# g1 inside the splits of the frames, three products of ones, Wo over all partitions, four low parts of W on GpSimd

## The edit

- `x_scale` and its staging tile are gone. ScalarE writes the high parts from the turned frames in four instructions of 128 columns to a call, with g1 as the activation's scale per partition; VectorE writes the low parts in four `scalar_tensor_tensor` (frames times g1, less the high part).
- Three products of ones instead of one, and the low part of W's step 7 goes from VectorE to GpSimd.
- Wo is loaded in four DMAs over all 128 partitions, one for each head of a group, instead of four over 32 partitions; each half is split as soon as its two are there.
- The calls of all five lists stand in another order.

```diff
-POOL_W = (1, 3, 5)
-WARM_UPS = 1
+POOL_W = (1, 3, 5, 7)
+WARM_UPS = 3
...
+        def turned_block(j, k):
+            t, m = TILES[j]
+            return x_bank[j][k // HALF][:, k % HALF * P:k % HALF * P + m], slice(t, t + m)
...
             def load_wo():
                 sp.wait_ge(wqkv_lo_s, WQKV_PIECES)
-                for g in range(GROUPS):
-                    sp.dma_start(wo_raw[quadrant(g)], Wo[g * P:(g + 1) * P].rearrange("(e d) n -> d e n", d=HEAD)).then_inc(wo_here[g], 16)
+                by_head = Wo.rearrange("(g e d) n -> e g d n", e=PER, d=HEAD)
+                for e in range(PER):
+                    sp.dma_start(wo_raw[:, e, :], by_head[e]).then_inc(wo_here[e], 16)
...
 # the DMA list
+            load_rows(1)
             load_b()
-            load_rows(1)
             load_w(2)
-            load_tables()
+            load_w(3)
             load_rows(2)
-            load_w(3)
             load_w(4)
             load_gates()
+            load_tables()
             load_wqkv(0)
+            load_unit(0)
+            load_unit(1)
             load_wqkv(1)
             load_wqkv(2)
-            load_unit(0)
-            load_unit(1)
...
 # x_turn(1, 0) and (2, 1), x_product: the banks are free with the low parts, not with the scaling
-                    pe.wait_ge(x_scaled, 1)
+                    pe.wait_ge(x_lo_s, HALF)
-                    pe.wait_ge(x_scaled, 3)
+                    pe.wait_ge(x_lo_s, KX + HALF)
-                pe.wait_ge(x_lo_s, 2 * j + k // HALF + 1)
+                pe.wait_ge(x_lo_s, KX * j + k + 1)
...
 # TensorE's list
             spread_row(0)
+            x_turn(1, 0)
             spread_row(1)
             x_product(0, 0)
-            x_turn(1, 0)
+            x_product(0, 1)
             x_turn(1, 1)
-            x_product(0, 1)
+            x_product(0, 2)
+            x_product(1, 0)
+            x_product(0, 3)
+            x_turn(2, 0)
             fold_turn(0)
-            x_product(0, 2)
-            x_turn(2, 0)
             x_turn(2, 1)
-            x_product(0, 3)
-            x_product(1, 0)
-            x_product(1, 1)
             x_product(0, 4)
...
             x_product(2, 6)
+            unit_product(0)
             fold_turn(2)
             h_turn(0)
             x_product(2, 7)
+            unit_product(1)
             y_fold(2)
             project(0, 0)
+            h_turn(1)
             project(0, 1)
-            h_turn(1)
-            unit_product(0)
-            unit_product(1)
...
             def x_high(j, i):
-                act.wait_ge(x_scaled, 2 * j + i + 1)
-                nc.scalar.activation(x_half(x_hi, j, i), scaled_half(j, i), ACT.Copy).then_inc(x_hi_s, 1)
+                act.wait_ge(columns_here, 16)
+                act.wait_ge(x_turned, 2 * j + i + 1)
+                for k in range(i * HALF, (i + 1) * HALF):
+                    src, at = turned_block(j, k)
+                    mm = nc.scalar.activation(x_hi[:, k, at], src, ACT.Copy, scale=extra[:, k, 0:1])
+                mm.then_inc(x_hi_s, 1)
...
 # ScalarE's list
             load_columns()
             load_qkv_bias()
+            ident_high()
             load_row_vectors()
+            extra_high()
+            x_high(0, 0)
             bias_high()
-            extra_high()
             w_high(0)
-            x_high(0, 0)
             x_high(0, 1)
+            w_high(1)
             b_high()
-            w_high(1)
-            rows_evacuate()
+            x_high(1, 0)
             w_high(2)
             w_high(3)
-            x_high(1, 0)
-            x_high(1, 1)
             w_high(4)
             w_high(5)
+            x_high(1, 1)
+            rows_evacuate()
             w_high(6)
-            coef_high(0)
+            gate_tanhs()
             w_high(7)
...
-            def x_scale(j, i):
-                ...
-                nc.vector.tensor_tensor(scaled_half(j, i), src, g1, ALU.mult).then_inc(x_scaled, 1)
             def x_low(j, i):
                 dve.wait_ge(x_hi_s, 2 * j + i + 1)
-                split_low(x_half(x_lo, j, i), scaled_half(j, i), x_half(x_hi, j, i)).then_inc(x_lo_s, 1)
+                for k in range(i * HALF, (i + 1) * HALF):
+                    src, at = turned_block(j, k)
+                    nc.vector.scalar_tensor_tensor(out=x_lo[:, k, at], in0=src, scalar=extra[:, k, 0:1],
+                                                   in1=x_hi[:, k, at].bitcast(F32), op0=ALU.mult, op1=ALU.subtract).then_inc(x_lo_s, 1)
```

More of the change, by code:

```diff
@@ L164, in audio_tower @@
         probT = sb("probT", [P, 2, HEADS, Q])
-        x_staged = probT[:].rearrange("p i a q -> p i (a q)")
         row_max, row_sum, row_inv = sb("row_max", [P, 2, HEADS]), sb("row_sum", [P, 2, HEADS]), sb("row_inv", [P, 2, HEADS])
@@ L189, in audio_tower @@
             "columns_here", "gates_here", "rows_here", "bo_here", "qkv_bias_here", "tables_here", "out_stored"))
-        x_turned, x_scaled, x_hi_s, x_lo_s = map(sem, ("x_turned", "x_scaled", "x_hi_s", "x_lo_s"))
+        x_turned, x_hi_s, x_lo_s = map(sem, ("x_turned", "x_hi_s", "x_lo_s"))
         extra_hi_s, extra_lo_s, w_hi_s, y_acc = map(sem, ("extra_hi_s", "extra_lo_s", "w_hi_s", "y_acc"))
@@ L348, in _ @@
             load_unit(3)
+            load_output_bias()
             load_unit(4)
-            load_output_bias()
+            load_unit(5)
             slot_values(0)
             slot_values(1)
-            load_unit(5)
-            load_unit(6)
             slot_values(2)
             slot_values(3)
+            load_unit(6)
             load_unit(7)
@@ L418, in x_product @@
                     pe.wait_ge(rows_out, 1)
-                elif j == 1:
-                    pe.wait_ge(x_scaled, 2)
-                pe.wait_ge(x_lo_s, 2 * j + k // HALF + 1)
+                pe.wait_ge(x_lo_s, KX * j + k + 1)
                 w_split(pe, k)
@@ L465, in project @@
                     pe.wait_ge(bias_on_set, 1)
-                    pe.wait_ge(x_scaled, 2 * NT - 1)
+                    pe.wait_ge(x_lo_s, NT * KX - HALF)
                 elif j == 1:
@@ L588, in unit_product @@
                 if u == 0:
-                    pe.wait_ge(x_scaled, 2 * NT)
+                    pe.wait_ge(x_lo_s, NT * KX)
                 elif u >= 2:
@@ L625, in _ @@
             x_product(0, 7)
+            x_product(1, 1)
             x_product(1, 2)
@@ L629, in _ @@
             y_fold(0)
+            fold_turn(1)
             x_product(1, 4)
+            turn_angles()
             x_product(1, 5)
-            turn_angles()
-            fold_turn(1)
             x_product(1, 6)
             x_product(1, 7)
-            turn_f_bias()
             y_fold(1)
@@ L642, in _ @@
             x_product(2, 5)
+            turn_f_bias()
             x_product(2, 6)
+            unit_product(0)
             fold_turn(2)
@@ L660, in _ @@
             project(2, 0)
+            project(2, 1)
+            k_turn(2)
             q_turn(1)
-            project(2, 1)
+            unit_product(2)
             scores(1)
-            k_turn(2)
-            unit_product(2)
             q_turn(2)
             unit_product(3)
+            scores(2)
             values(0)
-            scores(2)
             scores(3)
+            unit_product(4)
             values(1)
-            unit_product(4)
             unit_product(5)
@@ L678, in _ @@
             wo_tile(1)
+            f_turn(0)
             wo_tile(2)
-            f_turn(0)
             unit_product(7)
@@ L810, in wo_high @@
             def wo_high(i):
-                for g in range(GROUPS):
-                    act.wait_ge(wo_here[g], 16)
+                for e in range(PER // 2 * i, PER // 2 * (i + 1)):
+                    act.wait_ge(wo_here[e], 16)
                 act.wait_ge(y_acc, NT)
@@ L860, in _ @@
             x_high(2, 1)
-            ident_high()
+            coef_high(0)
+            sums_high()
             wqkv_high(0)
-            sums_high()
             coef_high(1)
+            angles_evacuate()
+            unit_tanhs(0, 0)
+            unit_tanhs(0, 1)
             f_bias_high()
-            angles_evacuate()
+            unit_tanhs(1, 0)
+            unit_tanhs(1, 1)
             wqkv_high(1)
-            gate_tanhs()
-            wqkv_high(2)
             h_normalise(0)
@@ L872, in _ @@
             h_high(0)
[L873 to L876, removed]
+            wqkv_high(2)
+            wf_high(0)
             h_normalise(1)
+            h_high(1)
             unit_tanhs(2, 0)
+            mask_high()
             values_out(0)
-            h_high(1)
             wo_high(0)
-            wf_high(0)
+            unit_tanhs(2, 1)
+            queries_out(0)
             h_normalise(2)
-            queries_out(0)
-            mask_high()
+            h_high(2)
             values_out(1)
-            h_high(2)
-            unit_tanhs(2, 1)
             unit_tanhs(3, 0)
@@ L892, in _ @@
             exponentials(0)
+            values_out(2)
             queries_out(1)
-            values_out(2)
```

(109 more changed lines are left out.)

## What the kernel has to compute

```python
h = x[:, :368].reshape(128, 23, 1024)                # 16 frames of 64 to a token
h = layer_norm(layer_norm(h, g1, b1) @ W + b, g2, b2)     # 1024 -> 512, eps 1e-6
a = norm(h)                                          # eps 1e-5
Q, K, V = rope(a @ Wq + bq), rope(a @ Wk + bk), a @ Wv + bv   # 16 query heads of 32, 4 key groups
h = h + softmax(mask(Q K^T / sqrt(32))) V @ Wo + bo  # causal, inside the 23 tokens
w = ((sigmoid(pweight) - sigmoid(nweight)) * (exps * sigmoid(mask_weight))).sum(-1) * scale
h = h + norm(h) @ w.T + bias                         # bias: pbias, nbias, bexps rounded to 4 bits
```

## Where the time went without the edit

| what | value |
|---|---|
| time, median of 3 runs | 94.21 us (93.21 to 95.1) |
| the profiled execution, its own time | 93.32 us |
| its span, slowest core | 91.4 us (cores 88.5 to 91.4) |
| TensorE matmul, busy | 81.1 us, 89% |
| VectorE / ScalarE / GpSimd, busy | 68.9 (75%) / 49.7 (54%) / 30.0 us (33%) |
| DMA | 16.03 MB, mean 175 GB/s |
| w_low on VectorE, 128x512, mean | 842 ns |
| w_low on GpSimd, 128x512, mean | 1290 ns |
| TensorE idle ahead of the first turn, for the DMA of the frames | 3.6 us |

### One profiled run, no edit

The page is one execution under the profiler, slowest core; times in us unless marked ns, Lnnn a source line. Parts: engine busy times, 40 slices in busy tenths (PEclk is TensorE's granted clock), DMA queues, the critical chain, the costliest instruction groups (busy, mean ns, idle before and its releaser), DMA issues.

```text
span 91.4 us, 2033 instructions; the slowest of 8 cores (88.5 to 91.4 us)
## 1 busy us (share of the span) xinstructions
PE 81.1 (89%) x708; PEld 60.1 (66%) x708; DVE 68.9 (75%) x163; ACT 49.7 (54%) x80; POOL 30.0 (33%) x60
## 2 busy tenths in 40 slices
PE   5317999998999997999996899999998999899980
PEld 2016548875667864995994699557573787578970
DVE  0016999899899999998895998788988755946330
ACT  0503846898508238965059993959693833832000
POOL 6700253250873542043350304502079702100000
PEclk9999999999999999999999999999999999999999
DMA  2799899970989739259999915859239000002041
GB/s 25 193 228 212 241 325 318 278 243 12 278 262 366 247 50 320 89 104 247 229 308 274 316 56 162 309 98 329 71 110 371 4 0 0 0 0 79 29 172 57
DMA packets 13718, 16.03 MB, mean 175 GB/s; under 512 B 1079, under 2 KB 11431, under 8 KB 13708
## 3 DMA queue, kind: packets, MB, share of 16 engines
q1 hardware_dynamic: 13416, 15.87, 59.2%
q10 hardware_dynamic: 292, 0.03, 0.3%
HBM read 14.96 MB, written 0.75 MB: 172 GB/s over the span
## 4 chain that ended last, share of the span: by engine, by line
PE 53%; DVE 21%; ACT 9%; DMA 8%; issue 4%; POOL 1%; ACTq 0%; DVEq 0%; POOLq 0%
DMA qkv_bias<-in_qkv_bias 8%; PE s_bank L368 5%; PE s_bank L370 5%; PE s_bank L369 5%; PE wide L370 5%; PE wide L369 5%; PE wide L368 5%; DVE stats L1070 4%; PE unit_bank L595 4%; DVE wqkv_lo L1128 4%; PE wide L388 4%; PE s_bank L525 3%; ACT norm L704 2%; DVE h L1206 2%; PE wide L541 2%
## 5 line engine op out<-in xcount | busy, mean ns | idle before, releaser
L368 PE MATMUL s_bank<-weights,acts 128*128 128x512 f32 (+1 forms) x24 | 11.0, 458 | 0.2 <-DVE weights L1128 0.2
L370 PE MATMUL s_bank<-weights,acts 128*128 128x512 f32 (+1 forms) x24 | 9.7, 404 | 0.0
L369 PE MATMUL s_bank<-weights,acts 128*128 128x512 f32 (+1 forms) x24 | 9.7, 403 | 0.0
L368 PE MATMUL wide<-weights,acts 128*128 128x512 f32 (+2 forms) x24 | 8.6, 360 | 0.0
L370 PE MATMUL wide<-weights,acts 128*128 128x512 f32 (+2 forms) x24 | 8.6, 357 | 0.0
L369 PE MATMUL wide<-weights,acts 128*128 128x512 f32 (+2 forms) x24 | 8.5, 356 | 0.0
L949 POOL TENSOR_TENSOR q_stage<-row_stage,with_sin 128x256 f32<-128x256 f32 (+1 forms) x6 | 4.4, 736 | 11.4 <-DVE with_sin L1254 11.4
L369 PE MATMUL wide<-wqkv_lo,hT_hi 128*128 128x384 f32 (+1 forms) x24 | 8.1, 337 | 0.0
L370 PE MATMUL wide<-wqkv_hi,hT_lo 128*128 128x384 f32 (+1 forms) x24 | 8.1, 337 | 0.0
L368 PE MATMUL wide<-wqkv_hi,hT_hi 128*128 128x384 f32 (+1 forms) x24 | 8.1, 336 | 0.0
L1070 DVE BATCH_NORM_STATS2 stats<-row_stage 128x6 f32<-128x512 f32 (+1 forms) x6 | 3.8, 678 | 4.2 <-DMA row_stage<-in_x_rows 4.2
(11 more groups left out here) (180 smaller groups left out, 217.3 us busy)
## 6 DMA issues: line engine op xcount, KB each, us to landing
unit_stage<-in_ffn_units SPq DMA_DIRECT2D x2, 1024.0 KB, 9.4
q_stage<-in_ffn_units SPq DMA_DIRECT2D x2, 1024.0 KB, 8.2
row_stage<-in_ffn_units SPq DMA_DIRECT2D x2, 1024.0 KB, 5.9
w_stage<-in_ffn_units SPq DMA_DIRECT2D x2, 1024.0 KB, 7.7
w_stage<-in_W SPq DMA_DIRECT2D x3, 512.0 KB, 11.4
w_stage<-in_Wqkv SPq DMA_DIRECT2D x3, 512.0 KB, 5.2
row_stage<-in_x_rows SPq DMA_DIRECT2D x2, 512.0 KB, 8.3
w_stage<-in_Wo SPq DMA_DIRECT2D x4, 256.0 KB, 5.9
```

Source lines behind the costliest of these rows:

```text
L368: nc.tensor.matmul(bank, lh, rh, start=first, stop=False)
L369: nc.tensor.matmul(bank, lh, rl, start=False, stop=False)
L370: return nc.tensor.matmul(bank, ll, rh, start=False, stop=last)
```

## Forecast, written ahead of the run

The prediction took TensorE, busy for 89% of the span, to bound the kernel. From 94.2 us it took 0.6 us for the lead at 23 us and 1.0 us for later gaps: 92.6 us, range 90.6 to 94.6 us.

## Measured

Run time went up by 17.0%.

The changed kernel takes 111.5 us (median, 109.75 to 111.81) against 93.98 us, 1.170 times the time before (95% interval 1.155 to 1.185). The profiled execution took 109.75 us; its slowest core has a span of 108.0 us. Its page: busy time by engine, then the span in 40 slices of 2.7 us (busy tenths of TensorE, its granted clock, the DMA engines' share).

What follows compares the result with a forecast made beforehand.

Steps and rivals of the forecast that it cites:

- bad case: Ahead of `x_product(0,0)`: row vectors land 2 us late, hold TensorE, nothing is regained, 96.2 us; slower by over 2%: 0.11.
- Three products of ones lift the clock, 2.4 us: Before the spread rows: the clock rises early, saving 1.8 us on the spreads and 0.6 us on three products.
- Most of it is lost at 16 to 20 us, since the evacuation of the spread rows holds `fold_turn(0)`: At 16 to 20 us: spread rows out near 18.5 us, so `fold_turn(0)` holds TensorE for 2 to 3 us.
- VectorE is relieved by 3 us: On VectorE: fewer scalings and a low part less, more small splits, 3 us net, off the path while TensorE is full.
- TensorE is 0 to 1 us ahead at 23 us: At 23 us: `x_product(0,7)` ends near 22.3 us against 22.98 us, with one more product still to do.
- term of 0.6 us: The gain up to 23 us as entered in the sum, taken off 94.2 us.
- Later gaps, 2.5 us in all, close by 1 us: After 23 us: TensorE's gaps, some 2.5 us, shrink by about 1 us through relieved VectorE and `unit_product(0)` as filler.

## Looking back

### Why the prediction was wrong

The forecast was 92.6 us, a gain of 1.6 us, with at most 96.2 us as the bad case; 111.5 us were measured, 1.170 times the time before.

**The main cause is the list of DMA loads, in two parts.** First, each DMA of the new load of Wo has a source of four strided blocks of 32 rows: from 43 to 47 us the DMA engines' share is two tenths and the rate mostly near 100 GB/s, against nine tenths and some 200 GB/s and more before. With the rows of Wo laid together and all else as changed, the share is near nine tenths again and a quarter of Wo lands in 3.6 us. Put into the kernel before by itself, this load makes it 1.065 times as long (1.051 to 1.079). The Trainium skill, "DMA: Bandwidth & Descriptors", section "Why a DMA increments its semaphore by 16 and not by 1", says that a DMA is dealt to the largest number of engines up to 16 that divides the slowest dimension of both of its sides; for 4 blocks and 128 partitions that is 4 engines. By that rule the share would be a quarter, an estimate, and the trace agrees with its two tenths. Second, the load of unit 6, the seventh of the eight 1 MB loads of the last stage's weights, stands behind 18 small copies whose issue holds the queue for 16.83 us, where nine stood before, and is issued at 73.01 us instead of 59.42 us. That load alone, moved behind the other nine copies in the kernel before, makes it 1.053 times as long (1.043 to 1.064). With both repaired the changed kernel takes 96.19 us, 1.024 times the time before (1.014 to 1.035); with unit 6 alone moved back 102.49 us (one run), with Wo's rows alone laid together 104.63 us (one run), with the old load of Wo alone put back 102.91 us. What makes up the last 2.4% was not isolated.

**The clock multiplies each gap.** After 48 us TensorE stands for 4.1, 2.1 and 3.2 us, some 9.4 us beside a loss of 16.6 us in span; the kernel before has no gap over 0.9 us there. Behind each of these gaps the granted clock falls to 0.5, the lower of the two levels (1.2 GHz), and the same products are further apart. TensorE's timeline of the changed kernel:

```profile
52.55 0.66 PE L453 MATMUL turn_bank<-ident,norm 128*128 128x128 f32 x4 [4.11 <-ACT norm L701]
...
55.28 0.52 PE L367 MATMUL wide<-wqkv_hi,hT_hi 128*128 128x384 f32 x1
55.60 0.52 PE L368 MATMUL wide<-wqkv_lo,hT_hi 128*128 128x384 f32 x1
...
57.02 0.33 PE L367 MATMUL wide<-wqkv_hi,hT_hi 128*128 128x384 f32 x1
57.19 0.34 PE L368 MATMUL wide<-wqkv_lo,hT_hi 128*128 128x384 f32 x1
```

They start 0.32 us apart until 56.5 us, then 0.17 us. In the forecast a gap cost its own length only.

**The steps of the forecast, one by one.**

- "Three products of ones lift the clock, 2.4 us": the mechanism was right. A spread row took 1.02 us where two took 3.62 us, and on the slowest core the first product with W started at 10.68 us instead of 12.05 us. But the kernel before started it at 9.21 to 12.15 us on its eight cores and the changed one at 10.65 to 11.32 us, so only the late cores gained at this place. How much of that the whole kernel kept was not measured by itself.
- "Most of it is lost at 16 to 20 us, since the evacuation of the spread rows holds `fold_turn(0)`" (the turn of the tokens' mean and deviation): the loss was there, the cause was another. The evacuation began at 15.25 us, W's steps 4 and 5 were there at 13.20 us and not near 15.5 us as estimated, and `fold_turn(0)` waited for nothing. On the slowest core TensorE stood from 13 to 15.12 us ahead of `x_product(0,2)`, which waited for VectorE's `w_low(2)`, the low part of W's step 2, done only at 14.87 us, and ran at the lower clock from 16 to 19 us. VectorE was held by GpSimd there, as the last section shows.
- "VectorE is relieved by 3 us": mis-sized. Its busy time fell from 68.9 to 68.6 us. Four small splits take 1.12 us where a scaling and a large split took 0.68 + 0.69 us, so six calls give back about 1.5 us, and the low part that moved to GpSimd another 0.7 us; other calls took most of that again. ScalarE pays for it: four high parts take 1.14 us where one took 0.61 us, and its busy time rose from 49.7 to 53.6 us.
- "TensorE is 0 to 1 us ahead at 23 us": too high on the slowest core. `x_product(0,7)` ended 0.18 us earlier, but one more product was still to do, as the forecast itself had noted; with it TensorE was 0.5 us behind (`x_product(1,2)` started at 23.52 us against 22.98 us). The forecast's term of 0.6 us was not there. The six cores without the long gap at 13 us started that product at 20.6 to 21.4 us, the eight cores before at 21.0 to 23.1 us.
- "Later gaps, 2.5 us in all, close by 1 us": this is the step that failed. They grew instead, to the 9.4 us above. The step was argued from VectorE's load and a filler product. The lines moved in the DMA list behind the loads of W, and the new shape of Wo's load, stood in the diff and got no term at all, although the share of the DMA engines was nine tenths at 42 to 50 us in the profile before and ScalarE there already waited 4.4 us for Wo.
- The bad case named the row vectors, issued late: on some cores TensorE waited 0.5 to 0.8 us for them, nothing more.

### What to carry to other kernels

Where a diff reorders or reshapes loads, price the list of DMAs as one more engine: for each load, when its queue reaches it, what stands ahead of it (here 0.7 to 1.4 us for each small copy of up to 11.5 KB in the mean of nine) and how many engines the shape of its source can keep busy. Spreading the load of Wo over all partitions cost 6.5% here, as its source was four strided blocks. And each new gap of TensorE over 2 us cost more than its length here, as the clock fell behind it.

### What the runs showed of the hardware that was not expected

- GpSimd held VectorE up. Core 2 of the changed kernel, timelines of the two engines:

```profile
12.98 1.18 DVE L1089 TENSOR_SCALAR fold<-moment_x 128x3 f32<-128x3 f32 x1
```
```profile
12.87 1.26 POOL L941 TENSOR_TENSOR weights<-w_stage,weights 128x512 fp32r<-128x512 f32 x1 [1.44 <-ACT weights L718]
```

  An instruction on 3 columns, 0.16 us before, lasted until GpSimd's low part was done. Behind it stood `w_low(2)`, and behind that TensorE's gap of 2.05 us. On core 0 the same instruction began at 12.56 us, ahead of GpSimd's at 12.92 us, took 0.17 us, and the gap was 0.53 us. On core 1 it was `w_low(2)` itself that began just behind GpSimd's (13.38 us against 13.34 us): it took 1.77 us instead of 0.68 us, and the gap was 1.74 us. The Trainium skill, "SBUF — State Buffer", section "Who interferes with whom", tells that `tensor_scalar` can enter a mode that needs the ports shared with GpSimd, and that whoever issues first holds them for the whole instruction. The trace agrees. GpSimd's four low parts took 1.58 us in the mean, against 1.29 us for three before.
- In the changed kernel, core 2 was granted 0.81 for long dense stretches after 68 us, a value between the two levels; products of 512 columns were 0.26 us apart there, against 0.23 us. Core 0 of the same run was granted 1.00 from 84 to 90 us, and the slowest core before 1.00 throughout. The time it took is in the 16.6 us, and its share was not isolated; it is not the main part, as core 1, granted 1.00 from 90 us on, took 106.6 us against 108.0 us. The Trainium skill, "TensorE: Matmul & The Clock Gate", section "Part 1: The HAM clock gate (the "warmup" mystery)", tells of such a third state of 13/16, which a peak-current limiter grants a whole die; no run here shows what set it off, and here it differed between cores of a die.
- A DMA that keeps two tenths of the engines busy also slows what is issued behind it: the fourth 1 MB unit of the last stage's weights took 14.9 and 16.4 us to land with the new load of Wo ahead of it, 9.4 to 10.6 us without. Issuing the output bias and the two units behind it held the queue for 10.4 us, against 7.6 us with the old load of Wo put back.
- Repairing one of the two faults let the other one cost more: with Wo's rows alone laid together, TensorE's wait for unit 6 on the slowest core grew from 3.2 to 9.0 us.
